# Seven PSUM banks in one row for scores and side items, and second-layer maxima re-ordered by array half

### What does this kernel compute?

```python
x = L0_attn_x                                   # (1, 2048, 128)
x = _layernorm(x + _L0_attn_ref(x, ...))
x = _layernorm(x + _L0_ffn_ref(x, ...))
x = _layernorm(x + _L1_attn_ref(x, ...))
x = _layernorm(x + _L1_ffn_ref(x, ...))

def _L1_attn_ref(x, Wq, bq, Wk, bk, Wv, bv, Wo, bo):    # H, G = 16, 4; HD = 8
    q = (x @ Wq.T + bq).reshape(b, n, G, hpg, HD)
    k = (x @ Wk.T + bk).reshape(b, n, G, HD)
    v = (x @ Wv.T + bv).reshape(b, n, G, HD)
    scores = jnp.einsum('bqghd,bkgd->bghqk', q, k) * scale
    attn = jax.nn.softmax(scores, axis=-1)
    y = jnp.einsum('bghqk,bkgd->bqghd', attn, v).reshape(b, n, d)
    return y @ Wo.T + bo
```

### Which lines change?

The function `facing` walks the list of steps and swaps second-layer `max` steps with one of the next few of the same chunk and group, so that a `max` that stands beside a `scores` or another `max` lies in the other half of the array. Then each step is given its bank ahead of time. Up to the first second-layer `scores` the rings are as before (sides 0 to 3, scores 6 and 7); from there on every side item and every `scores` step takes the next of the seven banks 5, 6, 7, 0, 1, 2, 3 in turn, and TensorE waits for the step that used that bank before, whichever kind it was. Waits that named a side item's ring place now name its bank's own count.

```diff
-        SCORE_BANKS = (2, 3)
+        SIDE_BANKS, SCORE_BANKS = (0, 1, 2, 3), (6, 7)
+        ALL_BANKS = (5, 6, 7, 0, 1, 2, 3)
...
+        def facing(steps):
+            out, half = list(steps), None
+            for i in range(len(out)):
+                kind = out[i][0]
+                if kind == "scores" and out[i][1] == 1:
+                    half = out[i][6] % 2
+                elif kind == "max" and out[i][1] == 1:
+                    if half is None:
+                        after = next((s for s in out[i + 1:] if s[0] not in BANKLESS), ("",))
+                        half = 1 - after[6] % 2 if after[0] == "scores" else None
+                        here = half
+                    else:
+                        here = 1 - half
+                    j, near = i, 0
+                    while here is not None and out[j][2] % 2 != here and near < APART:
+                        j = next(n for n in range(j + 1, len(out)) if out[n][0] in ("max", "row_max") + BY_POOL)
+                        near = near + 1 if out[j][0] == "max" and out[j][5:] == out[i][5:] else APART
+                    if near < APART:
+                        out[i], out[j] = out[j], out[i]
+                    half = out[i][2] % 2
+                elif kind not in BANKLESS:
+                    half = None
+            return out
...
-        program = padded(program)
+        program = padded(facing(program))
+        for step in program:
...
+            shared = shared or is_score and step[1] == 1
+            if shared:
+                bank = ALL_BANKS[turn % len(ALL_BANKS)]
+                turn += 1
+            elif is_score:
+                bank = SCORE_BANKS[len(bank_of_score) % len(SCORE_BANKS)]
+            else:
+                bank = SIDE_BANKS[len(bank_of_side) % len(SIDE_BANKS)]
+            (before_score if is_score else before_side).append(freed_by[bank])
...
+            if is_score:
+                freed_by[bank] = (exp_done, len(bank_of_score) + 4)
+            else:
+                uses[bank] += 1
+                freed_by[bank] = (side_free[bank], uses[bank])
+                freed_at.append(freed_by[bank])
...
-                pe.wait_ge(side_free[k % NS], n.side // NS + k // NS + 1)
-                bank = ps[:, k % NS, :]
+                if before_side[k] is not None:
+                    pe.wait_ge(*before_side[k])
+                bank = ps[:, bank_of_side[k], :]
...
-                pe.wait_ge(exp_done, n.units + 4 + max(0, u + 1 - nb))
-                dst = ps[:, 8 - nb + u % nb, :]
+                if before_score[u] is not None:
+                    pe.wait_ge(*before_score[u])
+                dst = ps[:, bank_of_score[u], :]
```

More of the change, by code:

```diff
@@ L174, in build @@
         OUT_BANKS = (4, 5)
-        SCORE_BANKS = (2, 3)
+        SIDE_BANKS, SCORE_BANKS = (0, 1, 2, 3), (6, 7)
+        ALL_BANKS = (5, 6, 7, 0, 1, 2, 3)
         ld = {n: sem("loaded_" + n) for n in ("x", "query", "keys", "attn0", "ffn0", "attn1", "moe", "const", "masks")}
         side_full = sem("side_full")
-        side_free = [sem(f"side_free{b}") for b in range(NS)]
+        side_free = [sem(f"side_free{b}") for b in range(8)]
         shifted = sem("shifted")
@@ L530, in build, with released @@
             program += steps1(chunk, False, chunk == NC - 1)
-        program = padded(program)
+        program = padded(facing(program))
+        bank_of_side, bank_of_score, before_side, before_score, freed_at = [], [], [], [], []
+        freed_by = [(side_free[b], 1) if b in SIDE_BANKS else None for b in range(8)]
+        uses, turn, shared = [1] * 4 + [0] * 4, 0, False
+        for step in program:
+            is_score = step[0] == "scores"
+            if not is_score and not is_side(step):
+                continue
+            shared = shared or is_score and step[1] == 1
[7 more added lines that the diff above has]
+            (before_score if is_score else before_side).append(freed_by[bank])
+            (bank_of_score if is_score else bank_of_side).append(bank)
+            if is_score:
[4 more added lines that the diff above has]
+                freed_at.append(freed_by[bank])
+        def released(k):
+            return freed_at[k]
         def parts(engine, walk):
@@ L563, in walk @@
                             if row == 2 * LAT:
-                                sp.wait_ge(side_free[k % NS], n.side // NS + k // NS + 2)
+                                sp.wait_ge(*released(k))
                             for h in range(HG):
@@ L733, in scores @@
                 _, layer, c, g, it, kt, h = step
-                nb = SCORE_BANKS[layer]
                 q0 = first_query(layer, c, kt)
-                pe.wait_ge(exp_done, n.units + 4 + max(0, u + 1 - nb))
-                dst = ps[:, 8 - nb + u % nb, :]
+                if before_score[u] is not None:
+                    pe.wait_ge(*before_score[u])
+                dst = ps[:, bank_of_score[u], :]
                 if layer == 0:
@@ L770, in walk @@
                 at, made_at, tails_at, tails = {}, {}, {}, 0
-                if not is_zero(n.side):
-                    for j in range(NS):
-                        pe.wait_ge(side_free[j], n.side // NS + 1)
                 for step in steps:
@@ L799, in walk @@
                             j = at[name]
-                            pe.wait_ge(side_free[j % NS], n.side // NS + j // NS + 2)
+                            pe.wait_ge(*released(j))
                             if kind == "max":
@@ L856, in side_item @@
                 kind = item[0]
-                bank = ps[:, k % NS, :]
+                bank = ps[:, bank_of_side[k], :]
                 tiles = bank.rearrange("p (q d) -> p q d", d=D)
-                free = side_free[k % NS]
+                free = side_free[bank_of_side[k]]
                 def full():
@@ L960, in walk @@
                         q0 = first_query(layer, c, kt)
-                        nb = SCORE_BANKS[layer]
                         act.wait_ge(score_full, n.units + u + 1)
                         act.wait_ge(pv_done, n.units + u + 1)
-                        nc.scalar.activation(PR[:, u % NP_RING, q0:QC], ps[:, 8 - nb + u % nb, q0:QC], ACT.Exp,
+                        nc.scalar.activation(PR[:, u % NP_RING, q0:QC], ps[:, bank_of_score[u], q0:QC], ACT.Exp,
                                              scale=SCALE[layer]).then_inc(exp_done, 1)
@@ L1069, in walk @@
                     if kind in BY_POOL:
-                        pool.wait_ge(side_free[k % NS], n.side // NS + k // NS + 2)
+                        pool.wait_ge(*released(k))
                         dst = of_parts(step)[0]
@@ L1076, in walk @@
                     if kind == "sum":
-                        pool.wait_ge(side_free[last % NS], n.side // NS + last // NS + 2)
+                        pool.wait_ge(*released(last))
                         sum_experts(step[1], 3 * (n.tiles + tiles))
@@ L1177, in side_item @@
                     return
-                bank, free = ps[:, k % NS, :], side_free[k % NS]
+                bank, free = ps[:, bank_of_side[k], :], side_free[bank_of_side[k]]
                 tiles = bank.rearrange("p (q d) -> p q d", d=D)
@@ L1349, in walk @@
                     if mine and own is not None and not (kind == "max" and own_kind == "max"):
-                        dve.wait_ge(side_free[own % NS], n.side // NS + own // NS + 2)
+                        dve.wait_ge(*released(own))
                         own = None
```

### What does the profiler show before the change?

One profiled execution on the slowest core, in us unless ns is written; L12 is line 12 of the kernel. 1 busy time (PEld: TensorE's weight loads), 2 busy tenths in 40 slices (PEclk: granted clock), 3 DMA queues, 4 the chain that ended last, 5 costly groups with the idle time before them and its releaser, 6 DMA issues.

```text
span 1446.6 us, 19134 instructions
## 1 busy us (share of the span) xinstructions
PE 1302.3 (90%) x6337; PEld 559.4 (39%) x6337; DVE 1054.9 (73%) x2243; ACT 832.9 (58%) x1633; POOL 183.0 (13%) x299
## 2 busy tenths in 40 slices
PE   4699889999999865899999999999999999999884
PEld 3354444444343423333334333333434333333332
DVE  4577877796545487688778879888878887887324
ACT  3235445545555401477777666777666776777660
POOL 5111020102010300100000120000130000000033
PEclk8679999999999965699999999999999999999996
DMA  4000000000000000000000000000000000000000
GB/s 101 23 23 23 23 1 23 23 1 1 1 1 1 1 0 1 1 1 1 1 1 1 1 1 8 1 1 1 1 8 1 1 1 1 1 1 1 1 8 8
DMA packets 10738, 10.85 MB, mean 8 GB/s; under 512 B 2856, under 2 KB 7520, under 8 KB 10640
## 3 DMA queue, kind: packets, MB, share of 16 engines
q1 hardware_dynamic: 9632, 8.84, 2.5%
q0 software_dynamic: 1008, 0.79, 0.3%
HBM read 3.66 MB, written 1.05 MB: 3 GB/s over the span
## 4 chain that ended last, share of the span: by engine, by line
PE 72%; DVE 15%; ACT 7%; issue 4%; POOL 2%; SPq 1%; DMA 0%; DVEq 0%; POOLq 0%; ACTq 0%
PE ps L763 25%; PE ps L744 17%; PE ps L664 8%; DVE MP L1209 6%; PE ps L740 5%; ACT PR L965 4%; PE ps L669 3%; PE ps L726 2%; PE ps L660 2%; PE ps L693 1%; DVE ps L1206 1%; PE ps L675 1%; PE ps L704 1%; PE ps L629 1%; POOL qc L1051 1%
## 5 line engine op out<-in xcount | busy, mean ns | idle before, releaser
L965 ACT ACTIVATE PR<-ps 128x512 f32<-128x512 f32 (+2 forms) x1344 | 698.4, 586 | 409.5 <-PE ps L744 213.8
L1209 DVE TENSOR_REDUCE MP<-ps 128x1 f32<-128x512 f32 x1216 | 767.6, 684 | 179.8 <-PE ps L664 132.0
L763 PE MATMUL ps<-PR,V 128*32 128x512 f32 (+2 forms) x2688 | 433.3, 604 | 1.2 <-ACT OS L853 0.7
L744 PE MATMUL ps<-Q,KO 64*128 64x512 f32 x1024 | 367.0, 471 | 27.1 <-ACT PR L965 21.1
L664 PE MATMUL ps<-KO,Q 64*128 64x512 f32 x1024 | 352.8, 449 | 18.0 <-DVE MP L1209 12.3
L744 PEld LDWEIGHTS ps<-Q,KO 64*128 64x128 f32 x1024 | 155.6, 188 | 359.1 <-ACT PR L965 290.2
L664 PEld LDWEIGHTS ps<-KO,Q 64*128 64x128 f32 x1024 | 164.9, 193 | 77.4 <-DVE MP L1209 39.0
L669 PE MATMUL ps<-KO,QO 96*128 96x512 f32 (+2 forms) x320 | 124.7, 431 | 26.1 <-DVE QO L1190 10.0
L740 PE MATMUL ps<-QO,KO 97*128 97x512 f32 (+3 forms) x320 | 140.6, 453 | 3.6 <-issue 1.3
L763 PEld LDWEIGHTS ps<-PR,V 128*32 128x32 f32 (+1 forms) x2688 | 73.6, 115 | 131.2 <-ACT PR L965 65.7
L740 PEld LDWEIGHTS ps<-QO,KO 97*128 97x128 f32 x320 | 60.9, 196 | 128.6 <-ACT PR L965 80.7
(11 more groups left out here) (191 smaller groups left out, 800.0 us busy)
## 6 DMA issues: line engine op xcount, KB each, us to landing
QO<-Q SPq DMA_DIRECT2D x72, 64.0 KB, 2.0
Q<-MR SPq DMA_DIRECT2D x64, 2.0 KB
result<-V SPq DMA_DIRECT2D x4, 256.0 KB, 2.3
H<-in_L_attn_wq SPq DMA_DIRECT2D x1, 512.0 KB, 3.4
HQT<-in_L_attn_wo SPq DMA_DIRECT2D x1, 512.0 KB, 5.8
ew<-in_L_ffn_expert_w POOLq DMA_DIRECT2D x1, 512.0 KB, 4.0
bq<-in_L_attn_bq POOLq DMA_DIRECT2D x12, 0.1 KB, 3.5
wd<-in_L_ffn_w_down SPq DMA_DIRECT2D x1, 176.0 KB, 4.7
```

The lines of the kernel that those rows point to most:

```text
L744: m = nc.tensor.matmul(dst[:, :], KO1[rows, g, kt * P:(kt + 1) * P], Q1[rows, it, h // 2, :], start=True, stop=True)
L763: nc.tensor.matmul(dst, VO[layer][:, kt, g, :], PR[:, u % NP_RING, q0:QC], start=kt == 0, stop=kt == key_tiles(layer, c) - 1).then_inc(pv_ ...
L965: nc.scalar.activation(PR[:, u % NP_RING, q0:QC], ps[:, 8 - nb + u % nb, q0:QC], ACT.Exp, scale=SCALE[layer]).then_inc(exp_done, 1)
L1209: v.tensor_reduce(MP[:, buf, h, q, kc:kc + 1], bank[:, 0:w], AX, ALU.max).then_inc(free, 1)
```

### How long did it take before?

| what | before |
|---|---|
| median of 3 runs | 1450.37 us |
| the profiled execution's own time | 1448.44 us |
| its span | 1446.6 us |
| TensorE matmul, busy | 1302.3 us (90%) |
| VectorE, busy | 1054.9 us (73%) |
| ScalarE, busy | 832.9 us (58%) |
| chain that ended last, by engine | PE 72%, DVE 15%, ACT 7%, issue 4% |
| chain that ended last, the costliest lines | L763 25%, L744 17%, L664 8%, L1209 6% |

### Did it help?

The edit saved 3.3% of the run time.

The changed kernel took 1401.05 us (median of 4 runs, 1397.76 to 1401.86) against 1449.77 us for the kernel before: a ratio of 0.9665, with an interval of 0.9641 to 0.9689, or 48.7 us less.

What follows compares the result with a forecast made beforehand. Full groups wait for the first exponential's bank, with a floor of 2.54 us per four reductions. Order 19, last iteration 6, sparse groups 2: 27 us, less VectorE holds 25 us, giving 1425 us, 8 in 10 between 1403 and 1442.

Steps and rivals of the forecast that it cites:

- The order: Second-layer groups: a third of 256 have maxima in the wrong order, each losing 0.22 us; reordering saves 19 us.
- The third: Share of second-layer groups in the wrong order, estimated from 84 exponentials in 60 us, 2.84 us a group, 2.68 after deductions.
- Full groups gain from the order alone: Second-layer groups with four maxima: sharing banks only moves the exponential wait to the fourth maximum; reductions floor them at 2.54 us.
- Sparse groups outside the last iteration: Sparse groups of the first chunk may add 2 us from losing the bank wait.
- The last iteration: Its 16 groups with few maxima lose the bank wait; the fourth score goes some 0.38 us earlier, 6 us in all.
- The feared wait on reductions: Scores wait for a reduction seven steps back where VectorE is behind; 0.04 us a group, order gaining nothing: 1460 us.

### Why was the prediction wrong in size?

The main cause of the 48.7 us: the groups of four scores in the second layer got shorter. Where seven steps share seven banks, the fourth score no longer waits for the first exponential; where there are eight, a fourth maximum no longer trails a score of its own half behind that wait. In the profiled executions the sum over 255 groups fell from 803.5 to 755.0 us: by 15.4 us in the 34 groups with exactly three maxima, 9.0 in the 84 with four, 5.8 in the 46 with five, 10.7 in the 64 with four or five side items that are not all maxima, 6.7 in 13 groups with at most one side item, and 0.9 in the rest. Both parts of the change serve this. With the new order alone the kernel took 1430.82 us, with the shared banks alone 1414.46 us, against 1447.29 us for the kernel before, measured beside them: the banks are the larger part. In the eight of the sixteen iterations whose granted clock is 1.00 in every trace, the kernel before took 374.2 us, the order alone 362.7, the banks alone 356.2, and both together 351.7.

- **The order, said to be worth 19 us, measured 16.5 us alone by the medians**, and 23 us in the traces of iterations 0 to 13 (708.4 us before, 685.0 us with the order and the old rings there). Its size came near in part by luck. The forecast took a third of 256 groups to be in the wrong order, at 0.22 us each; the list of steps has 165 groups with a maximum right behind a score of its own half, of which 31 are left. The third rested on 84 exponentials in the window from 940 to 1000 us; the trace has 83, and with them the same sum gives more than half of the groups. The 2.83 us group that the forecast compared with a 2.61 us one had five maxima, two of them wrong; groups of four maxima in the wrong order do show 2.84 us against 2.61.
- **"Full groups gain from the order alone" failed.** With the banks alone, groups of exactly four maxima took 225.0 us in sum, with order and banks 224.7, before 233.7. The forecast saw that the fourth maximum would wait for the first exponential, at the same place as the fourth score did. It did not see that score and maximum then no longer start together behind that wait, so their halves stop mattering. With the shared banks and nearly all pairs put in the wrong half (804 of 827) such a group took 2.61 us at the median, and the kernel 1414.46 us, as with shared banks and the old order (460 wrong).
- **Sparse groups outside the last iteration, said to be worth 2 us, gained 15.4 us in groups of three maxima alone. This is the step that failed.** The forecast took every group there for eight steps, but 37 of 256 have three side items and fit in seven banks. The 34 with exactly three maxima fell from 92.0 to 76.6 us, and to 77.4 us with the banks alone; their median went from 2.61 to 2.23 us, and in iteration 14 to 2.12 us, 0.49 us less where 0.38 us had been reckoned. 22 of them lie in iterations 0 to 13. Iteration 14 (48 maxima, where most have 64) went from 46.7 to 40.1 us, and was not in the sum at all: the window that the forecast read as the last iteration, 1320 to 1380 us, lay in iteration 14 for its first 33 us.
- **The last iteration, said to give 6 us, gave 6.6 us** (48.4 to 41.8 us). The cause held: with few side items the fourth score lost its wait. The size is luck, as it was reckoned at 0.38 us in each of 16 groups: four groups without a side item fell from 11.9 to 7.7 us, nine with one from 28.4 to 25.9 us, and two with two side items stayed at 8.2 us.
- **The feared wait on reductions** came (30.5 us before `scores`) and was small beside what the banks gave back. It is real where banks are fewer: with four banks for scores and three for side items the maxima waited 110.5 us for reductions, and the kernel took 1455.91 us.
- **How tight the count of banks is, the forecast did not ask.** With six shared banks instead of seven the kernel took 1446.28 us, as long as before the change. Groups of three maxima were back at 88.8 us, and groups of four took 2.73 us at the median, not 2.61.

Open: the groups with other side items among the maxima fell by 10.7 us in sum (129.6 to 121.7, 104.5 to 101.7); which wait ends last there was not followed item by item. With the order and the old rings groups of five maxima took 138.1 us in sum, in the changed kernel 141.6; the difference lies in the iterations 5, 9 and 12, and its cause was not followed. The 12 us that the shared banks give on top of the order in the first fourteen iterations are a difference of single traces, in which a dip of the clock can hide a few microseconds; 10.8 us of them lie in the eight iterations at full clock.

### What carries over to other kernels?

Count the steps of one period of the in-order engine against the banks, for each kind of period and not for the average: here seven steps on seven banks left a group at 2.12 us, and an eighth, which waits for the consumer of the first step, at 2.60 us. When two users with different density share a small buffer, one row in order of use gives each what the other does not need; with the same order of steps, a fixed split of the same banks (four and three) was 0.5% slower than the kernel before, and the shared row 3.4% faster. Two improvements that act on the same wait (here the order of halves and the banks, in groups of four maxima) do not add up: in the eight iterations at full clock such groups took 162.2 us before, and 155.0 or 155.1 us with either or both. So read each group of periods alone before summing.

### What did the runs show of the hardware?

- Two matmuls over 64 rows in different halves of the array show the same start, and two in the same half start apart. The timeline of the kernel before has one pair of each kind behind the wait for the first exponential:

```profile
923.18 0.50 PE L744 MATMUL ps<-Q,KO 64*128 64x512 f32 x1 [0.22 <-ACT PR L965]
...
923.18 0.50 PE L664 MATMUL ps<-KO,Q 64*128 64x512 f32 x1
...
925.78 0.50 PE L744 MATMUL ps<-Q,KO 64*128 64x512 f32 x1
...
926.12 0.39 PE L664 MATMUL ps<-KO,Q 64*128 64x512 f32 x1
```

- The second pair lies in one half, and its maximum starts 0.34 us behind its score. A group of four maxima with all four pairs in the wrong half lasted 2.84 us at the median, only 0.23 us more than one in the right order.
- The granted clock can fall in a stretch of one execution: in the run with the order alone it was 0.80 on average in the last iteration, against 0.95 in the kernel before, and that iteration took 56.5 us instead of 48.4 us. From 1336 to 1355 us it was 0.50, the lower of the two levels (1.2 GHz), from 1365 us on 1.00 (2.4 GHz); in the 36 us before 1336 us TensorE had been busy for 30.4 us at 0.98. The runs of that kernel ranged over 13 us, those of the changed one over 4 us. What made the clock fall was not tested.
